# Graph attention in one kernel: the one-hot rows of Q and of the window strips made by ScalarE at the head of its round, with two buffers for those of Q

## The edit

DVE's `make_oht` goes, and so do the two L1796 in its `make_narrow`. ACT gets `one_hots` at the head of its round g, behind `weights_copy`. It makes `oht` for group g+1 and `to_win` for chunk g. A one-hot comes in two steps: |node of the partition - node of the edge| by an Abs activation whose bias is a column of SBUF, then Relu(1 - that), which is 1 where they are equal and 0 elsewhere. The order is two Abs of 128x256, two Abs of 128x128, one Relu of 128x512, one Relu of 128x256. The node numbers and the one-hot share the same columns (the Abs writes over the int32 numbers), with two buffers for group parity. SP loads the numbers into them as soon as `q_rows` of the group two before has read the buffer, and no longer waits for `oht_ready`. PE's `window_sums` waits for one more semaphore, `win_ready`; ACT's `to_win` step waits for `win_done` of the chunk two before.

```diff
         s_ring = spare((RING * TG + 2) * HEADS)
-        dst_row = spare(EG // 2).bitcast(I32).rearrange("p (h e) -> p h e", h=2)
-        oht = spare(EG // 2).rearrange("p (h e) -> p h e", h=2)
+        oht_flat = spare(EG)
+        oht = oht_flat.rearrange("p (k h e) -> p k h e", k=2, h=2)
+        dst_row = oht_flat.bitcast(I32).rearrange("p (k h e) -> p k h e", k=2, h=2)
...
-                def load_dst(g):
-
-                    wait(sp, oht_ready, g)
+                def load_dst(g, k):
+
+                    wait(sp, q_done, g * 2 - 2)
                     for r in range(2):
...
+                def one_hots(g, k, loads, c):
+
+                    if g is not None:
+                        act.wait_ge(dst_in[k], loads * 32)
+                        for half in range(2):
+                            last = nc.scalar.activation(oht[:, k, half, :], dst_row[:, k, half, :], ACT.Abs, scale=-1.0,
+                                                        bias=half_node[:, bass.ds(g * 2 + half, 1)])
+                        last.then_inc(oht_far, 1)
+                    if c is not None:
+                        wait(act, win_done, c - 1)
+                        for half in range(2):
+                            last = nc.scalar.activation(to_win[:, (k + 1) % 2, half, :], iota_f[:, :], ACT.Abs, scale=-1.0,
+                                                        bias=strip_rel[:, bass.ds(c, 1), half:half + 1].rearrange("p a b -> p (a b)"))
+                        last.then_inc(win_far, 1)
+                    if g is not None:
+                        act.wait_ge(oht_far, g + 1)
+                        nc.scalar.activation(oht[:, k, :, :], oht[:, k, :, :], ACT.Relu, scale=-1.0, bias=one[:, :]).then_inc(oht_ready, 1)
+                    if c is not None:
+                        act.wait_ge(win_far, c + 1)
+                        nc.scalar.activation(to_win[:, (k + 1) % 2, :, :], to_win[:, (k + 1) % 2, :, :], ACT.Relu, scale=-1.0, bias=one[:, :]
+                                             ).then_inc(win_ready, 1)
...
                     if not isinstance(g, int) or g:
                         weights_copy(c, kc)
+                    if not isinstance(g, int) or g < CHUNKS:
+                        one_hots(g + 1 if full else None, kc % 2, loads, g)
                     if full:
                         relu(g + 1, 0)
...
                 def window_sums(c, k):
 
                     pe.wait_ge(sums_copied, c + 1)
+                    pe.wait_ge(win_ready, c + 1)
...
-                def make_oht(g):
-
-                    dve.wait_ge(dst_in, g * 32 + 32)
-                    wait(dve, q_done, g * 2)
-                    for half in range(2):
-                        last = V.tensor_scalar(oht[:, half, :], dst_row[:, half, :], half_node[:, bass.ds(g * 2 + half, 1)], None, ALU.is_equal)
-                    last.then_inc(oht_ready, 1)
...
                     wait(dve, val_done, c * 2 - 2)
-                    wait(dve, win_done, c - 1)
                     V.tensor_tensor(narrow[:, k, :, :], iota_f[:, 0:STRIP].unsqueeze(1).to_broadcast([P, TG, STRIP]),
-                                    rel_tile[:, bass.ds(c * TG, TG)].unsqueeze(2).to_broadcast([P, TG, STRIP]), ALU.is_equal)
-                    for half in range(2):
-                        last = V.tensor_scalar(to_win[:, k, half, :], iota_f[:, :],
-                                               strip_rel[:, bass.ds(c, 1), half:half + 1].rearrange("p a b -> p (a b)"), None, ALU.is_equal)
-                    last.then_inc(narrow_ready, 1)
+                                    rel_tile[:, bass.ds(c * TG, TG)].unsqueeze(2).to_broadcast([P, TG, STRIP]), ALU.is_equal).then_inc(narrow_ready, 1)
```

31 lines of the change are left out of this document (18 added, 13 removed).

## The computation

```
Q = (h @ Wq).reshape(n, H, HD)
K = (h @ Wk).reshape(n, H, HD)
V = (h @ Wv).reshape(n, H, HD)
score = jnp.einsum('ehd,ehd->eh', Q[dst], K[src]) / np.sqrt(HD)
score = score + jax.nn.relu(efeat @ W1 + b1) @ W2 + b2
m = jax.ops.segment_max(score, dst, num_segments=n)
ex = jnp.exp(score - m[dst])
denom = jax.ops.segment_sum(ex, dst, num_segments=n)
alpha = ex / denom[dst]
out = jax.ops.segment_sum(alpha[:, :, None] * V[src], dst, num_segments=n)
return out.reshape(n, D) @ Wo + bo
```

## Where the time went without the edit

| | |
|---|---|
| median of 3 runs | 3339.93 us (3326.34 to 3346.44) |
| the profiled execution's own time | 3330.41 us |
| its span, first to last instruction | 3328.6 us |
| mean granted TensorE clock | 0.882 of full speed |
| busy, share of the span | PE 76%, PEld 58%, DVE 59%, ACT 21%, POOL 52% |
| attention | about 113 to 860 us of the span |

### One profiled run, no edit

One profiled execution on the slowest core, in us unless ns is written; L12 is line 12 of the kernel. 1 busy time (PEld: TensorE's weight loads), 2 busy tenths in 40 slices (PEclk: granted clock), 3 DMA queues, 4 the chain that ended last, 5 costly groups with the idle time before them and its releaser, 6 DMA issues.

```text
span 3328.6 us, 64436 instructions
## 1 busy us (share of the span) xinstructions
PE 2517.7 (76%) x18326; PEld 1946.3 (58%) x18430; DVE 1968.7 (59%) x6179; ACT 685.5 (21%) x1593; POOL 1739.7 (52%) x1779
## 2 busy tenths in 40 slices
PE   7688888887556555567667675777777799999997
PEld 6344444444355555555555554666566488888875
DVE  3498988888655555466666666676777511111222
ACT  3244444444100000101111111111111311111110
POOL 0476555553377777677777775777777100000000
PEclk9899999999587878778888887898888799999998
DMA  5898777774133333333333332333333123322221
GB/s 188 247 267 243 218 211 213 216 214 133 53 108 110 110 109 110 99 106 114 117 118 106 116 117 79 121 117 117 121 114 120 65 99 104 103 98 91 92 91 62
DMA packets 185642, 435.94 MB, mean 131 GB/s; under 512 B 42868, under 2 KB 89322, under 8 KB 185578
## 3 DMA queue, kind: packets, MB, share of 16 engines
q0 software_dynamic: 93184, 272.74, 28.3%
q1 hardware_dynamic: 88794, 159.17, 14.8%
q10 hardware_dynamic: 3600, 3.28, 0.3%
HBM read 390.51 MB, written 44.51 MB: 131 GB/s over the span
## 4 chain that ended last, share of the span: by engine, by line
PE 32%; POOL 25%; issue 20%; DVE 12%; DMA 6%; DVEq 1%; ACT 1%; SPq 1%; POOLq 0%; ACTq 0%
POOL gath L769 25%; PE banks L1417 17%; PE banks L1260 4%; DMA gath<-h_table,idx_slot 3%; PE banks L1307 2%; PE banks L1243 2%; DVE prod L1758 2%; PE banks L1318 1%; PE banks L1083 1%; PE banks L1195 1%; DVE rh L1762 1%; PE banks L1319 1%; DVE rh L1786 1%; PE banks L1246 1%; DMA misc<-counts 1%
## 5 line engine op out<-in xcount | busy, mean ns | idle before, releaser
L769 POOL DMA_INDIRECT gath<-h_table,idx_slot x1248 | 1285.0, 1030 | 371.2 <-issue 342.3
L1260 PE MATMUL banks<-onehot,gath 128*128 128x128 f32 x4992 | 776.2, 322 | 458.1 <-DMA gath<-h_table,idx_slot 429.9
L1260 PEld LDWEIGHTS banks<-onehot,gath 128*128 128x128 f32 x4992 | 725.7, 231 | 515.9 <-DMA gath<-h_table,idx_slot 424.4
L1417 PE MATMUL banks<-gath,misc 128*128 128x256 bf16 x1875 | 515.6, 275 | 0.0
L1417 PE MATMUL banks<-acc,misc 128*128 128x256 bf16 x2500 | 419.7, 276 | 21.3 <-DMA misc<-counts 12.0
L1318 PE MATMUL banks<-gath 128*128 128x512 bf16 x624 | 251.5, 426 | 75.0 <-DVE gath L1964 74.8
L1417 PEld LDWEIGHTS banks<-acc,misc 128*128 128x128 bf16 x2500 | 242.5, 98 | 68.5 <-issue 16.1
L767 POOL DMA_INDIRECT rh<-kv_table,idx_slot x208 | 218.5, 1050 | 121.9 <-PE banks L1234 66.5
L767 POOL DMA_INDIRECT gath<-kv_table,idx_slot x208 | 211.0, 1014 | 124.0 <-PE banks L1234 68.5
L1964 DVE TENSOR_SCALAR gath<-w_qkv 128x800 bf16<-128x800 f16 x728 | 257.3, 422 | 0.0
L1844 DVE TENSOR_TENSOR acc<-acc,banks 128x256 f32 x156 | 65.0, 417 | 324.3 <-PE banks L1260 323.9
(11 more groups left out here) (218 smaller groups left out, 3421.6 us busy)
## 6 DMA issues: line engine op xcount, KB each, us to landing
misc<-counts SPq DMA_DIRECT2D x75, 800.0 KB, 4.3
counts<-misc SPq DMA_DIRECT2D x26, 800.0 KB
gath<-h_table,idx_slot POOLq DMA_INDIRECT x1248
rh<-in_dst_rows SPq DMA_DIRECT2D x106, 128.0 KB
w_qkv<-in_ef_t SPq DMA_DIRECT2D x106, 128.0 KB
q_win<-q_table SPq DMA_DIRECT2D x210, 64.0 KB
rh<-mask_dram SPq DMA_DIRECT2D x424, 8.0 KB
kv_table<-onehot SPq DMA_DIRECT2D x25, 256.0 KB, 2.0
```

What stands on the lines that cost most here:

```text
L769: pool.indirect_dma_start(row_slot[:, k, t, :], None, source, row_index).then_inc(gath_done[k][t // HALF], 16)
L1260: last = nc.tensor.matmul(banks[:, 3 * k + c, 0:P], row_slot[:, k, t, c * P:(c + 1) * P], onehot[:, k, t, :], start=(t == 0), stop=(t == T ...
L1417: last = nc.tensor.matmul(banks[:, slot, 0:D], c_slot[:, slot, c, :], parts[n % 2][j][:, c, :], start=(c == 0 and j == 0), stop=(c == NB - ...
```

## On the chip

The kernel now needs 0.77% less time.

The changed kernel takes **3325.51 us**, the median of 20 runs; the kernel before, run beside it 20 times, 3344.99 us (3326.34 to 3359.01). The medians are 19.5 us apart. One of the 20, the one that was profiled, ran in a disturbed state at a granted clock of 0.197 and took 10971.58 us, and neither it nor the slowest of the others (they lie between 3292.15 and 3343.64) is in the ratio. The ratio is 0.9923, 95% interval 0.9901 to 0.9944, so by it 25.8 us less (19 to 33). Two more sets, of 7 and 6 runs, on two chips, gave 0.9935 (0.9907 to 0.9963) and 0.9898 (0.9860 to 0.9935). The forecast was 3326, 14 less. The profile shown here is that of the same kernel in the first set of experiments (`again`; its own time 3323.52 us, span 3321.5).

A forecast was written before the change was run, and what follows sets the result against it. DVE, without room in attention's loop, was taken as the bound, beside PE's path at round ends. Terms 3.1 + 8.2 + 1.0 + 0.5 + 1.3 = 14.1 us, off the median 3339.93, gave 3326 us; 8 in 10 range 3302 to 3344.

The forecast's parts named there:

- The bound: Attention loop: DVE has no room, ACT has; after `add_mlp` DVE's and PE's paths run side by side, the later ending it.
- Odd rounds: Odd rounds in mid-turn: DVE ends last by 0.36 us; product at 2.62 after `add_mlp`, gain 0.26 times 12, 3.1 us.
- Ends of turns: Last round of a loop turn: DVE last by 1.28 us; 3.91 becomes 3.00, gain 0.91 times 9, 8.2 us.
- Even rounds: After even rounds PE's Q rows run at half clock and end last; gain 0 in 16 rounds.
- Part 1: From the product to the next `add_mlp`; no gain forecast, everything taken from DVE being placed after `add_mlp`.
- Written-out rounds: Attention rounds outside the loop stretch: first seven after round 0 net 0, four more 1 us, a turn's end 0.5.
- ScalarE: Added activations: 2.95 us busy a round; relus of odd rounds 0.1 to 0.2 us late, covered by slack, cost 0.
- Busy times: Whole attention, 52 rounds: DVE's busy time falls by about 68 us, ACT's rises by about 153.
- The marks: Signs in the changed profile, such as the product's wait for Q rows in about 28 of 37 rounds.
- DVE alone: Rival, 8%: PE's half-clock stretches at even rounds' ends go and DVE sets the pace; 37 us gained, 3303 us.
- Lateness: Rival, 16%: late ScalarE relus eat the gain, 8 us in odd rounds, 3 to 5 in early ones; 3337 to 3340.
- The clock: Rival, 8%: late relus open a gap on PE and its clock falls to 0.50 in odd rounds too; 3350 us.

The follow-up runs named there:

- `late`: Changed kernel with one more Relu over the 512 columns of Q one-hot rows on ScalarE each round; attention ended at 832.62 us, loop 528.7.
- `nobody`: Changed kernel making the one-hot rows in the first two rounds only, afterwards just passing semaphores on; ratio to the kernel before 0.9925, loop 526.3 us.
- `early_after`: Changed kernel with PE's first-half Q rows product moved ahead of `turn_scores` in even rounds, right behind it otherwise; loop 530.8 us, attention 834.29.
- `q_only`: Changed kernel with the strips' comparisons left on DVE, only Q's one-hot rows on ScalarE; ratio to the kernel before 0.9997, again 0.9978.

## Afterwards

### Why the prediction was right, and where its sum was not

- *The bound.* Right: DVE without room, ScalarE with, and a second part in which DVE and PE end within fractions of each other. The 0.91 us taken from DVE brought 0.53 a round in the loop, 0.36 of it at the ends of rounds, not 0.91 and not 0.
- *Odd rounds.* Forecast 2.62, gain 0.26; measured 2.57, 0.31. The scan is held by PE's scores, as said. There are 10 such stretches in the loop, not 12, which makes 3.1 us both times.
- *Ends of turns.* Forecast 3.00, gain 0.91; measured 2.85, 1.07. At a turn the four comparisons occupied DVE longer: the scan started 540.88 - 538.90 = 1.98 behind `add_mlp` before and at 0.89 now.
- *Even rounds.* Forecast 0, measured 0.06, within what two executions differ by (0.30): PE at half clock stays last.
- *Part 1.* What the sum left out. The forecast took the end of the round to be all that could move. The wait of L1215 for exp, 15.9 us in 21 rounds, stood in the same list as the earlier trace rows and was not read; its going is worth some 2 us, in odd rounds and at turns. Most of the 4.0 us in even rounds comes from the half clock, which no longer reaches the window sums; no row of the forecast could have given them, and no run shows that they belong to the change. The forecast's 11.3 for the loop stands against 12.7 measured at the same places, 20.6 in all, and 14.1 for the attention against 20.8.
- *Written-out rounds.* Forecast 0, 1.0 and 0.5; measured +1.1 later, within what one kernel differs from itself. That nobody waits for transfers was wrong for ScalarE: some 12 to 13 us of early waits for the node numbers. With them its relus came 0.6 to 2.3 late in the first seven rounds, where 0.6 to 0.7 was forecast. The closing rounds gave the 1.3.
- *ScalarE.* Durations 0.49, 0.40, 0.68, 0.49 forecast; 0.50, 0.39, 0.71, 0.49 measured. Abs with int32 input and a pointer bias takes 499 ns, where L936 takes 492 for the same size. The lateness of 0.1 to 0.2 in odd rounds came as forecast, 0.12, at no cost that shows; the reason given for its being free was too tight, since `late` shows some 0.55 covered. The Trainium skill's rule ("ScalarE: Activation LUTs", Rules for kernel authors: such functions on VectorE) would have had the change cost. Its order of prices holds here (0.61 on DVE, 1.66 worked out for ScalarE); the conclusion does not, with a ratio of 0.9923 and a loop that is no faster with nobody doing the work.
- *Busy times.* Forecast -68 and +153; measured 1968.7 to 1922.9, -46 on DVE, and 685.5 to 814.7, +129 on ScalarE. I added durations that overlap.
- *The marks.* The wait for the Q rows does come 28 times, and the match with the forecast is luck: I had counted 16 even and 12 odd rounds; they are 19 even ones and 9 ends of turns (the branch). The odd rounds show no wait, the two paths ending 0.06 apart.
- *Rivals.* DVE alone did not become the pace (531.0 and 525.1, against some 511 if 37 us had gone). Lateness ate nothing in the loop; in the early rounds it may have eaten what the change gives there, by `nobody`. The clock did not fall in odd rounds: their Q rows take 1.13. The 0.94 for 0.93 is within the 0.01 allowed.

That the time of 3326 came out at 3325.51 is luck: the median before is 3344.99 over 20 runs, 5 higher than the one I went from, and the medians are 19.5 apart and not 14.1, so two errors of 5 cancel. By the ratio the gain is larger still, 25.8.

### What to carry to other kernels

Work taken from an engine that shares the end of a round with another counts only down to the other's end; but follow also who reads the shortened chain's last result (here exp, then PE, then the same engine half a round on), since a wait there can be a second gain, here about 2 of 20.6 us. Where a clock falls and rises within a round, count the slow rounds of each kernel before giving a gain to an edit: here they made some 3 of the 20.6, and half of what one half of the change gained. Before shortening the path that ends last at one place, ask whether the hole just behind it is fed by the same chain: two orders of PE's work gave ends of round 31 us apart in sum and the same loop. In an in-order DMA queue a wait moves along with its transfer, and its count must be worked out for the new place, with what stands behind it.

### What the runs showed of the hardware

- Filling the place of a PE stretch at half clock moved it in half of the rounds and removed it in the others: in `early_after` it left the Q rows in all 39 rounds (2.08 to 1.14 us) and fell on L1275 (1.16 to 2.07) in 10 of the 20 even ones. The time of the loop stayed.
- Such a stretch can also last longer where there are fewer of them. In `q_only` 10 of the 39 rounds have slow Q rows (19 in `again`), and the stretch behind one, against one of `again`:

```profile
382.40:388.40 6.00, 5.59 (x34) 3.44 (x35) 4.18 (x10) 2.21 (x9) 4.28 (x6) 0.50 0.86 272
```

```profile
384.40:387.40 3.00, 3.00 (x25) 1.92 (x27) 1.66 (x4) 1.42 (x6) 1.76 (x3) 0.50 1.03 292
387.40:388.40 1.00, 1.00 (x8) 0.35 (x5) 0.26 (x1) 0.00 (x0) 0.84 (x2) 0.80 1.02 405
```

- One kernel's executions differ by up to 7 us in the 850 of attention and 24 in the rest, and the waits for gathered rows by 65 us (459.1, 394.3), with spans 28.4 us apart.
